# A decoder layer with eight experts: expert matmuls in three rounded passes, their weights split during attention

### What is the reference?

```python
x = _layernorm(x + _L0_attn_ref(x, slope_rate, w_qkv, w_gate, w_out, rms_weight))
x = _layernorm(x + _L0_xattn_ref(x, ctx_512, ctx_512, Wc, bc))
x = _layernorm(x + _L0_ffn_ref(x, Wg, w1, w3, w2))
# attention, per head, with silu on q, k and v; masked scores (q k^T) * decay,
# times v, rms norm over all heads, gate, then w_out
# experts:
for e in range(8):
    h = silu(x @ w1[e].T) * (x @ w3[e].T)          # 256 -> 704
    out = out + combine[:, e:e + 1] * (h @ w2[e].T)  # 704 -> 256
```

### What was edited?

All expert matmuls go to the three-pass form. The expert weights (w1, w3 and w2 joined in one array, 4352 columns an expert, w2 padded to 768 rows) are split on the chip: from the third attention step on, each step loads a chunk of 1162 columns, ScalarE makes its high part, VectorE its low part, and both are stored to two DRAM arrays. The sync engine's loads for attention, the cross stage's inputs and the zero fills are issued step by step in one unrolled order. Experts are then loaded from those two arrays into three slots, w2 with them. Expert results are stored by tile number, and the second DRAM array shrinks from 8 MB to 25 tiles (3.3 MB); the gathers' row numbers are worked out for that. The scores compute only the two 64 x 64 blocks that the mask leaves. The cross stage gets extra matmuls whose result is not used. The scaled output weights are made straight from the raw ones, without the copy in between, and one step later; the arranging of the cross values moves behind the attention.

```diff
-SLOTS = 4
+SLOTS = 3
+W13 = KT * 2 * INTER
+WF = W13 + ITILES * HID
+SKEW = 2
+CHUNKS = STEPS - SKEW
+CHUNK = 1162
...
+            def load_chunk(c):
+                sp.dma_start(wf_raw[c % 2][:, :], d["wf"][:, c * CHUNK:(c + 1) * CHUNK]).then_inc(s_wf[c % 2], 16)
+            def store_high(c):
+                sp.wait_ge(s_wfh, c + 1)
+                sp.dma_start(wf_hi[:, c * CHUNK:(c + 1) * CHUNK], wf_h[c % 2][:, :].bitcast(F32)
+                             ).then_inc(s_sth[c % 2], 16)
+            def store_low(c):
+                sp.wait_ge(s_wfl, c + 1)
+                sp.dma_start(wf_lo[:, c * CHUNK:(c + 1) * CHUNK], wf_l[c % 2][:, :].bitcast(F32)
+                             ).then_inc(s_stl[c % 2], 16)
...
+            def step_loads(n):
+                i, s, c = n // 4, n % 4, n - SKEW
...
+                if c >= 1:
+                    store_low(c - 1)
+                    if c + 1 < CHUNKS:
+                        load_chunk(c + 1)
+                cross_loads(n)
+                if n >= 16 and n % 2 == 0:
+                    fill_x((n - 16) // 2)
+                if n in (19, 23, 27):
+                    t0 = 2 * (n - 19)
+                    fill_y(t0, t0 + 8)
+                if c >= 0:
+                    store_high(c)
...
+            def load_expert(e):
+                for w, of in ((w_h, wf_hi), (w_l, wf_lo)):
+                    for c in range(4):
+                        cols = slice(c * PART, (c + 1) * PART)
+                        sp.dma_start(w[:, e % SLOTS, cols].bitcast(F32),
+                                     of[:, e * WF + c * PART:e * WF + (c + 1) * PART]).then_inc(s_ew, 16)
+                sp.wait_ge(s_ew, 128 * (e + 1))
...
+                act.wait_ge(s_wf[par], 16 * (done + 1))
+                if not first:
+                    act.wait_ge(s_sth[par], 16 * done)
+                    act.wait_ge(s_wfl, n - SKEW - 1)
+                nc.scalar.activation(wf_h[par][:, :], wf_raw[par][:, :], ACT.Copy).then_inc(s_wfh, 1)
...
+            def chunk_low(it, s):
...
+                nc.vector.tensor_tensor(wf_l[par][:, :], wf_raw[par][:, :], wf_h[par][:, :],
+                                        ALU.subtract).then_inc(s_wfl, 1)
...
                 for s in range(4):
                     step(it, s, first)
-                    if s == 0 and first:
-                        dve.wait_ge(s_zero, 32)
                     if s == 2:
                         if not last:
                             dve.wait_ge(s_pg, 4 * it + 2)
                             split_a(it + 1, 0, 3 * it + 4)
-                        scale_out(it)
                     if s == 3 and not last:
                         dve.wait_ge(s_pv, 4 * it + 4)
                         split_v(it + 1, 3 * it + 5)
+                    if not (first and s <= SKEW):
+                        chunk_low(it, s)
+                    if s == 3:
+                        scale_out(it)
...
+                per = 1 if isinstance(m, int) and m == 0 else 2
                 for j in range(TH):
-                    t = slice(j * P, (j + 1) * P)
-                    ins = mm(ps_s[:, t], kT[par][:, t], qT[par][:, t], start=True, stop=True)
+                    for b in range(per):
+                        n = P // per
+                        t = slice(j * P + b * n, j * P + (b + 1) * n)
+                        ins = mm(ps_s[b * n:(b + 1) * n, t], kT[par][:, t], qT[par][:, t], start=True, stop=True)
...
                 if has(p):
+                    if p >= 1 and has(p + 2):
+                        pe.wait_ge(s_sub, 2 * (p + 2))
+                        keep_busy(2, ps_sc[0][:, 2 * P:4 * P], ones[:, :], wc[:, 0, :])
...
                     turn(ps_x, lambda k: xo[:, k * P:(k + 1) * P], s_xot)
+                    if not has(p + 2):
+                        keep_busy(1, ps_sc[0][:, 2 * P:4 * P], ones[:, :], wc[:, 0, :])
...
                         for g in range(2):
-                            for k in range(KT):
-                                col = g * INTER + c * HB
-                                ins = mm(sc_all[:, 2 * c + g, 0:HB], xtT[par][:, k, :],
-                                         w13[:, bass.ds(at, 1), k, col:col + HB].rearrange("p a n -> p (a n)"),
-                                         start=(k == 0), stop=(k == KT - 1))
+                            passes = [(x, w, k) for x, w in ((xt_h, w_l), (xt_l, w_h), (xt_h, w_h)) for k in range(KT)]
+                            for n, (x, w, k) in enumerate(passes):
+                                col = k * 2 * INTER + g * INTER + c * HB
+                                ins = mm(sc_all[:, 2 * c + g, 0:HB], x[par][:, k, :],
+                                         w[:, bass.ds(at, 1), col:col + HB].rearrange("p a n -> p (a n)"),
+                                         start=(n == 0), stop=(n == len(passes) - 1))
...
-                    for k in range(ITILES):
-                        rows = P if k < ITILES - 1 else ITAIL
-                        ins = mm(ps_x[:, 0:HID], hidT[nxt][0:rows, k, :],
-                                 w2[0:rows, bass.ds(at1, 1), k, :].rearrange("p a n -> p (a n)"),
-                                 start=(k == 0), stop=(k == ITILES - 1))
+                    passes = [(x, w, k) for x, w in ((hidT_h, w_l), (hidT_l, w_h), (hidT_h, w_h))
+                              for k in range(ITILES)]
+                    for n, (x, w, k) in enumerate(passes):
+                        col = W13 + k * HID
+                        ins = mm(ps_x[:, 0:HID], x[nxt][:, k, :],
+                                 w[:, bass.ds(at1, 1), col:col + HID].rearrange("p a n -> p (a n)"),
+                                 start=(n == 0), stop=(n == len(passes) - 1))
```

More of the change, by code:

```diff
@@ L70, in decoder_layer, with split_sb @@
         x_rows = sb("x_rows", [P, TT, HID])
+        splits = ExitStack()
+        def split_sb(name, dt=F32):
+            return splits.enter_context(nc.sbuf_tensor(name, [P, CHUNK], dt))
+        wf_raw = [split_sb(f"wf_raw{i}") for i in range(2)]
+        wf_h, wf_l = [], []
+        for i in range(2):
+            wf_h.append(split_sb(f"wf_h{i}", F32R))
+            wf_l.append(split_sb(f"wf_l{i}", F32R))
+        splits.close()
+        x1T = [sb(f"x1T_{i}", [P, KT, P]) for i in range(2)]
+        prob = [sb(f"prob{i}", [P, XH, SEQ]) for i in range(2)]
+        probT = [sb(f"probT{i}", [P, 4, P]) for i in range(2)]
+        xoT = sb("xoT", [P, KT, P])
+        x2T = sb("x2T", [P, KT, P])
+        z2 = [sb(f"z2_{i}", [P, HID]) for i in range(2)]
+        xo = sb("xo", [P, HID])
         x2 = sb("x2", [P, TT, HID])
+        st2 = sb("st2", [P, TT, 6])
+        mv2 = sb("mv2", [P, TT, 2])
+        best = sb("best", [P, TT, E])
         k_all = sb("k_all", [P, BATCHES, 2, P])
@@ new lines, in cross_loads @@
+            def cross_loads(n):
+                if n == 6:
+                    sp.dma_start(k_all[:, :, :, :].rearrange("p b f n -> p b (f n)"),
+                                 zero[:, None, :].to_broadcast([P, BATCHES, 2 * P])).then_inc(s_kz, 16)
+                    v_flat = v_all[:, :, :, :].rearrange("p b g n -> p (b g n)")
+                    sp.dma_start(v_flat.rearrange("p (c n) -> p c n", n=P),
+                                 zero[:, None, 0:P].to_broadcast([P, BATCHES * GROUPS * VW // P, P])
+                                 ).then_inc(s_vz, 16)
+                if n == 7:
+                    for hh in range(2):
+                        sp.dma_start(ctx_rows[hh * SEQ:(hh + 1) * SEQ, :, :],
+                                     d["ctx"].rearrange("(b t) d -> t b d", t=SEQ)).then_inc(s_cl, 16)
+                if 8 <= n < 16:
+                    r, hh = (n - 8) // 2, n % 2
+                    if n == 8:
+                        sp.wait_ge(s_kz, 16)
+                    for f in range(2):
+                        p0, g = r * ROWS + hh * HD, 2 * f + r // 2
+                        sp.dma_start(k_all[p0:p0 + HD, :, f, hh * SEQ:(hh + 1) * SEQ],
+                                     d["ctxT"][g * HD:(g + 1) * HD, :].rearrange("d (b t) -> d b t", t=SEQ)
+                                     ).then_inc(s_kl, 16)
+                if n == 16:
+                    sp.dma_start(x_rows[:, :, :], d["x"].rearrange("(t p) n -> p t n", p=P)).then_inc(s_xr, 16)
+                if n == 17:
+                    sp.dma_start(wc[:, :, :], d["wcT"].rearrange("(k p) n -> p k n", p=P)).then_inc(s_wl, 16)
+                    sp.dma_start(wg[:, :, :], d["wgT"].rearrange("(k p) n -> p k n", p=P)).then_inc(s_wl, 16)
+                    sp.dma_start(bc[:, :], d["bc"].to_broadcast([P, HID])).then_inc(s_wl, 16)
@@ new lines, in step_loads @@
+            def step_loads(n):
+                i, s, c = n // 4, n % 4, n - SKEW
+                if s == 0:
+                    if i >= 1:
+                        sp.wait_ge(s_wosp, i)
+                        load_wo(i)
+                    if i + 1 < PAIRS:
+                        sp.wait_ge(s_wvsp, i + 1)
```

(54 more changed lines are left out.)

221 lines of the change are left out of this document (124 added, 97 removed).

### Where does the old version spend its time?

One profiled execution on the slowest core, in us unless ns is written; L12 is line 12 of the kernel. 1 busy time (PEld: TensorE's weight loads), 2 busy tenths in 40 slices (PEclk: granted clock), 3 DMA queues, 4 the chain that ended last, 5 costly groups with the idle time before them and its releaser, 6 DMA issues.

```text
span 588.2 us, 10120 instructions
## 1 busy us (share of the span) xinstructions
PE 540.0 (92%) x3472; PEld 446.7 (76%) x3473; DVE 255.2 (43%) x564; ACT 188.8 (32%) x355; POOL 111.5 (19%) x159
## 2 busy tenths in 40 slices
PE   7999999999999999999997799889999999999940
PEld 6989899898998989989795588756766676676720
DVE  5363543626336263452546876442222222222246
ACT  4453333433334333343305744112222212122200
POOL 2030210211102111111124546610000000000164
PEclk9999999999999999999989978999999999999985
DMA  8920020201102020069999466620322331100133
GB/s 256 308 94 2 6 84 0 89 0 41 48 0 89 0 63 26 0 154 261 347 348 340 155 215 210 219 71 28 125 68 94 125 98 62 36 27 27 37 101 123
DMA packets 47320, 64.38 MB, mean 109 GB/s; under 512 B 9280, under 2 KB 39616, under 8 KB 46272
## 3 DMA queue, kind: packets, MB, share of 16 engines
q1 hardware_dynamic: 39712, 54.48, 29.3%
q10 hardware_dynamic: 6048, 5.38, 2.9%
q0 software_dynamic: 1536, 4.20, 2.2%
HBM read 36.72 MB, written 22.54 MB: 101 GB/s over the span
## 4 chain that ended last, share of the span: by engine, by line
PE 75%; DVE 10%; issue 9%; DMA 2%; POOL 2%; ACT 1%; ACTq 0%; DVEq 0%; POOLq 0%
PE ps_qkgv L1320 16%; PE ps_qkgv L1083 16%; PE ps_y L1339 10%; PE ps_qkgv L1095 8%; PE ps_y L1132 7%; PE ps_o L1117 4%; PE ps_s L1106 3%; DVE wo_s L803 2%; PE ps_s L1352 2%; PE ps_y L1211 1%; PE ps_y L1243 1%; PE ps_y L1067 1%; POOL y_got L665 1%; DVE pmax L876 1%; DVE prob L883 1%
## 5 line engine op out<-in xcount | busy, mean ns | idle before, releaser
L1320 PE MATMUL ps_qkgv<-w,xtT 128*128 x320 | 98.2, 460 | 1.3 <-issue 0.7
L608 POOL TENSOR_TENSOR sq_acc<-sq_acc,o_sq 128x512 f32<-128x512 f32 x32 | 47.5, 1485 | 222.9 <-ACT o_sq L434 216.4
L1320 PEld LDWEIGHTS ps_qkgv<-w,xtT 128*128 128x128 f32 x320 | 59.2, 190 | 31.4 <-issue 1.8
L1083 PE MATMUL ps_qkgv<-xh,w_l 128*128 128x512 f32 x192 | 65.2, 420 | 0.0
L1083 PE MATMUL ps_qkgv<-xh,w_h 128*128 128x512 f32 x192 | 59.4, 391 | 2.4 <-ACT w_h L396 2.4
L1339 PE MATMUL ps_y<-w,hidT 128*128 x240 | 59.1, 388 | 1.1 <-ACT hidT L558 1.1
L1083 PE MATMUL ps_qkgv<-xl,w_h 128*128 128x512 f32 x192 | 59.9, 393 | 0.0
L1021 DVE TENSOR_TENSOR hid<-act_h,ps_qkgv 128x352 f32<-128x352 f32 x40 | 20.8, 521 | 88.1 <-ACT act_h L543 88.1
L1339 PEld LDWEIGHTS ps_y<-w,hidT 128*128 128x128 f32 x240 | 42.4, 189 | 12.3 <-issue 8.0
L753 DVE TENSOR_TENSOR pT<-ps_s,decay 128x512 f32<-128x512 f32 x32 | 22.1, 690 | 66.9 <-PE ps_s L1106 66.9
L1083 PEld LDWEIGHTS ps_qkgv<-xh,w_h 128*128 128x128 f32 x192 | 36.0, 188 | 10.8 <-ACT w_h L396 2.6
(11 more groups left out here) (201 smaller groups left out, 902.6 us busy)
## 6 DMA issues: line engine op xcount, KB each, us to landing
w<-in_w SPq DMA_DIRECT2D x8, 1408.0 KB, 6.1
x_sorted<-zero SPq DMA_DIRECT2D x1, 8192.0 KB, 26.2
y_sorted<-zero SPq DMA_DIRECT2D x1, 8192.0 KB, 50.2
w_raw<-in_wa SPq DMA_DIRECT2D x16, 384.0 KB, 3.7
w<-in_w2a SPq DMA_DIRECT2D x8, 640.0 KB, 4.0
xt_rows<-x_sorted ACTq DMA_DIRECT2D x21, 128.0 KB, 2.0
y_sorted<-y_rows ACTq DMA_DIRECT2D x20, 128.0 KB, 1.7
wv_raw<-in_wv SPq DMA_DIRECT2D x8, 256.0 KB, 2.9
```

Source lines behind the costliest of these rows:

```text
L608: nc.gpsimd.tensor_tensor(half, half, o_sq[s % 2][:, :], ALU.add).then_inc(s_sqa, 1)
L1083: ins = mm(bank[:, :], w[:, k, which, :], x[:, k, toks], start=(i == 0), stop=(i == len(passes) - 1))
L1320: ins = mm(sc_all[:, 2 * c + g, 0:HB], xtT[par][:, k, :], w13[:, bass.ds(at, 1), k, col:col + HB].rearrange("p a n -> p (a n)"), start=(k ...
```

### What were the times without the change?

| what | us |
|---|---|
| time, median of 3 runs (lowest, highest) | 590.72 (589.43, 593.49) |
| the profiled execution: its time | 589.93 |
| the profiled execution: its span | 588.2 |
| TensorE busy in the span | 540.0 (92%) |
| VectorE, ScalarE, GpSimd busy | 255.2, 188.8, 111.5 |
| TensorE's waits for masked scores (pT) between 25 and 324 us | 4.4 in 7 waits |
| TensorE busy between 336 and 400 us | 55.17 of 64, mean granted clock 0.89 |
| TensorE busy between 410 and 560 us | 150.00 of 150 |

### Faster or slower?

Change in run time: -2.7%.

The changed kernel takes 576.61 us (median of 4 runs, 574.6 to 577.62) beside 590.66 us before: a ratio of 0.9729, 95% interval 0.9687 to 0.9772. The gain of 14 us is half of the 28 us forecast. Its profiled execution has a span of 575.9 us (588.2 before).

What follows compares the result with a forecast made beforehand. TensorE was taken as the bound: experts -28, waits for masked scores -4, late loads +4, scores -2, last chunk, copies, table and first split +3, fillers -1 sum to -28, hence 562 us, range 548 to 582.

Steps and rivals of the forecast that it cites:

- the price of an expert tile: Expert stage: a tile's hidden and output matmuls take 3.9 + 2.2 = 6.1 us instead of 7.53, 1.4 us less.
- that saving times 20 tiles, 28 us: Expert stage: 1.4 us less a tile, claimed to save about 28 us over 20 tiles.
- both have room there: Attention: splitting weights takes about 1.2 us of ScalarE and 1.4 us of VectorE a step, claimed to fit.
- 4 us of late loads: Attention: allowance of 4 us lost to late loads, with DMA named as the risk.
- 4 us of shorter waits for masked scores: Attention: scaling the output weights a step later relieves TensorE's 4.4 us of waiting, counted as 4 us saved.
- the strongest case for the other side: Attention: DMA sustains only some 200 GB/s, 9.2 us steps exceed 11, kernel takes 605 us; slower overall given 0.06.
- the forecast needed 315: Late in the attention: chunk traffic with the zero fills was claimed to near 315 GB/s.
- the narrower scores: Attention: scores by 64, between 5 us lost and 8 us saved over 32 steps, counted as 2 us saved.
- the fillers in the cross stage: Cross stage: extra matmuls were claimed to give back 1 us of clock.

### Why was the prediction right in its direction and half short in its size?

The kernel became faster, and 576.6 us lies within the range of 548 to 582 us, but the gain is 14 us where 28 were forecast. The main cause of what was measured: the three-pass form made the experts 23 us shorter, and the splitting of their weights during the attention took 15 us back. With the splitting taken out (the experts then load unsplit weights) and all else kept, the kernel takes 561.2 us.

Splitting works on one chunk of the weights in each attention step: the sync engine loads it, ScalarE makes its high part, VectorE subtracts to get its low part, and both parts are stored.

- Right: the price of an expert tile. The forecast took the spacing of the three-pass matmuls from the attention and came to 3.9 + 2.2 us for 4.74 + 2.79 us. The trace shows 3.8 to 4.1 and 2.15 us, a tile of 6.9 to 7.1 us where nothing waits instead of 8.54.
- Too high by 5 us: that saving times 20 tiles, 28 us. The stage got 23.0 us shorter. The 18 tiles in its middle saved 23.4 us, 1.3 us each, as eight of them now wait 0.2 to 0.5 us for weights or at the issue. The two ends of the stage saved nothing: the first tile's hidden matmuls took 6.4 us, mostly at the lower clock (0.61 granted from 402 to 408 us), after TensorE had waited 2.2 us for the low part of the tile's activations. With VectorE's reading of the step counts moved behind the first stages and five more fillers that wait fell to 0.2 us and the kernel got 5.8 us faster.
- The step that failed: that VectorE and ScalarE have room for the splitting in the attention ("both have room there"), so that it costs no more than 4 us of late loads, set off by 4 us of shorter waits for masked scores. It read the mean busy time of the two engines. The attention was expected to end about where it did, and it ended 9.2 us later; without the splitting it ends 18 us earlier than that. The waits for masked scores went from 4.4 to 2.0 us only. Three things took TensorE's time, and each went with a change of order while the work stayed the same.
  - Zero fills issued amid the chunks held up the sync engine's next issues. ScalarE waited 8.15 us for one chunk, with the activations that TensorE needed standing behind it. With the fills moved to the first step the kernel took 572.2 us.
  - At the end of the stage the last chunk and the scaling of the output weights stood on VectorE ahead of work that TensorE waited for (3.6 us, and then the lower clock). With this reordered too it took 569.2 us.
  - In the other steps the low part of a chunk met GpSimd's add in time and took 2.45 us instead of 1.36, and the load of the next chunk, which stands behind the store of the low part, went out late. With GpSimd's add cut to 32 of 512 columns the kernel got 5.9 us faster. With the low part made ahead of the gating, the multiplication of the attention's output by its gate, it got 6.0 us faster with all of the work done; ScalarE's waits for chunks, 24.0 us before, were gone as well, so the 6.0 us are not the collision's alone.
- Not the cause by itself: the load of the DMA engines, the strongest case for the other side. At 0.91 to 0.97 of their time TensorE lost nothing once the order was right; 341 GB/s were moved in one stretch, where the forecast needed 315. Before that the traffic did count: with the first two orders put right, leaving out the stores gave 4.2 us (565.0 instead of 569.2), as the chunks then came in time. The price of that case, 605 us, does not follow from its own numbers either: 1.8 MB on top of 102 GB/s over 9.2 us are 2.7 MB a step, which take 13.6 us at 200 GB/s and not just over 11.
- Not resolved: the narrower scores, counted with 2 us saved (576.7 us without them), and the fillers in the cross stage, counted with 1 us (577.5 us without them). In the trace the scores and the six matmuls behind them take 2.20 us together instead of 2.28, which would be 2.6 us over the 32 steps.

With the three changes of order and the new start of the experts the complete kernel takes 557.4 us, a ratio of 0.941 (0.936 to 0.946), 19 us under the change as it was made. The splitting is then nearly free: without it, but with the old start, the kernel took 561.2 us, and an estimate of 555.4 us for it with the new start (5.8 us less) leaves about 2 us. What is open: why about every second expert tile waits some 0.3 us, how much of the 5.8 us of the new start belongs to the order and how much to the fillers, and how the 6.0 us of the last order divide between the collision and the earlier loads; these were not tried apart.

### What carries over to other kernels?

Work moved into the shadow of a busy engine is not free because its engine has idle time: an engine works in order, so ask for each step what stands behind the new instruction and who waits for it, above all where it waits for a transfer. Place it where the engine would otherwise stand waiting, away from the times at which another engine is seen to hold it up, and early enough for the transfers that stand behind it. A stall can cost TensorE more than its length: after 3.5 us of waiting the granted clock was 0.50 for the next 4.5 us here.

### What did the runs show of the hardware?

- VectorE's subtract of two tiles in SBUF and GpSimd's add of two tiles in SBUF did not run at the same time here. The one that comes later seems to wait for the other's end: the subtract of 1162 columns took 2.45 us where GpSimd's add ended 1.2 us after it started, and 1.36 us alone; GpSimd's add took 1.89 us where VectorE's 768-column subtract ran on for 0.75 us after it started, and 1.28 to 1.30 us alone. The Trainium skill, GPSIMD Engine Reference, section "Key points", says that GpSimd shares its SBUF interfaces with VectorE, with contention for VectorE's instructions with two SBUF inputs. The trace agrees, and puts the price at nearly the whole overlap. Where the subtract was moved away, the scaling of the output weights met the add instead (a mean of 801 ns for its first part, where it had been 342), with no wait of TensorE to be seen.
- Two zero fills, 2.1 MB in pieces of 1 KB and 1.1 MB in pieces of 512 bytes, held up the sync engine's own issue: the next store took 6.43 us to issue, where most take 0.3 to 0.9 us. Issued in the first step instead, the second fill took 7.68 us and the load behind it 6.03 us.
- Three passes in the rounded format against plain float32: 24 matmuls of 352 columns in 3.8 to 4.1 us against 8 (16 records) in 4.74 us; 18 of 256 in 2.15 us against 6 in 2.79 us.
